# Two graph layers on one core: inputs laid out as they are loaded, the first loads and statistics reordered, one swish moved

**Trace summary.** One profiled execution on the slowest core, in us unless ns is written; L12 is line 12 of the kernel. 1 busy time (PEld: TensorE's weight loads), 2 busy tenths in 40 slices (PEclk: granted clock), 3 DMA queues, 4 the chain that ended last, 5 costly groups with the idle time before them and its releaser, 6 DMA issues.

```text
span 167.9 us, 2311 instructions
## 1 busy us (share of the span) xinstructions
PE 146.4 (87%) x841; PEld 113.6 (68%) x841; DVE 90.9 (54%) x241; ACT 62.8 (37%) x120; POOL 33.6 (20%) x58
## 2 busy tenths in 40 slices
PE   0049979899899999999699989879998999999991
PEld 0037747677678788887588645656787888888880
DVE  1585995999999920481252676784178240200310
ACT  3559222121111131441754770796389361000011
POOL 4199800000000400000302174777000000000000
PEclk9999999999999999999999999999999999999998
DMA  4999999999993300000024022301200000000033
GB/s 141 308 373 387 387 375 390 387 385 386 388 386 93 125 0 4 0 0 0 2 63 118 10 62 68 99 9 37 63 0 0 4 0 0 0 0 0 4 131 131
DMA packets 15169, 22.31 MB, mean 133 GB/s; under 512 B 1051, under 2 KB 5820, under 8 KB 15154
## 3 DMA queue, kind: packets, MB, share of 16 engines
q0 software_dynamic: 9184, 17.94, 37.9%
q1 hardware_dynamic: 5970, 4.18, 8.9%
HBM read 20.15 MB, written 2.10 MB: 133 GB/s over the span
## 4 chain that ended last, share of the span: by engine, by line
PE 64%; DMA 21%; ACT 5%; POOL 4%; DVE 3%; issue 2%; SPq 1%; DVEq 0%; ACTq 0%
DMA at_r<-adjT 17%; PE psB L1245 9%; PE psB L1246 9%; PE psA L998 8%; PE psA L997 8%; POOL at_r L371 4%; DMA x_sb<-x 4%; PE psB L1234 3%; PE psA L1234 3%; PE psB L966 3%; PE psB L967 3%; PE psA L1079 2%; PE psB L1196 2%; PE psB L1055 2%; PE psA L1210 1%
## 5 line engine op out<-in xcount | busy, mean ns | idle before, releaser
L966 PE MATMUL psB<-at_r,hi 128*128 128x512 f32 x64 | 28.5, 445 | 13.2 <-DVE lo L488 10.9
L512 DVE SCALAR_TENSOR_TENSOR odd<-at_r 128x2048 bf16<-128x2048 f32 x16 | 36.6, 2290 | 1.3
L967 PE MATMUL psB<-at_r,lo 128*128 128x512 f32 x64 | 26.5, 414 | 0.0
L997 PE MATMUL psA<-at_r,hi 128*128 128x512 f32 x64 | 26.1, 408 | 0.0
L966 PEld LDWEIGHTS psB<-at_r,hi 128*128 128x128 f32 x64 | 13.0, 203 | 19.2 <-DMA at_r<-adjT 16.2
L1245 PE MATMUL psB<-at_r,y_hi 128*128 128x512 f32 x64 | 25.2, 394 | 0.0
L998 PE MATMUL psA<-at_r,lo 128*128 128x512 f32 x64 | 25.0, 391 | 0.0
L1246 PE MATMUL psB<-at_r,y_lo 128*128 128x512 f32 x64 | 25.0, 390 | 0.0
L967 PEld LDWEIGHTS psB<-at_r,lo 128*128 128x128 f32 x64 | 12.9, 202 | 3.0 <-issue 0.5
L998 PEld LDWEIGHTS psA<-at_r,lo 128*128 128x128 f32 x64 | 12.1, 188 | 2.5 <-issue 0.2
L997 PEld LDWEIGHTS psA<-at_r,hi 128*128 128x128 f32 x64 | 12.0, 188 | 2.5 <-issue 0.2
(11 more groups left out here) (203 smaller groups left out, 218.9 us busy)
## 6 DMA issues: line engine op xcount, KB each, us to landing
at_r<-adjT POOLq DMA_DIRECT2D x16, 1024.0 KB, 19.7
x_sb<-x SPq DMA_DIRECT2D x4, 256.0 KB, 4.8
outT<-rt_sb SPq DMA_DIRECT2D x4, 256.0 KB, 2.7
rows<-xw_all SPq DMA_DIRECT2D x3, 256.0 KB, 2.3
rt_sb<-xT SPq DMA_DIRECT2D x1, 512.0 KB, 3.5
rows<-xw_all SPq DMA_DIRECT2D x2, 128.0 KB, 1.8
pattern_r<-pattern POOLq DMA_DIRECT2D x1, 256.0 KB, 3.1
plan_sb<-plan SPq DMA_DIRECT2D x1, 238.5 KB, 6.3
```

Of the source, the lines that this page charges most:

```text
L512: dve.scalar_tensor_tensor(odd, tile, 0.5, tile, ALU.is_gt, ALU.not_equal, accum_out=b.odd_sb[:, u:u + 1]).then_inc(s_odd, 1)
L966: pe.matmul(bank(4 + c % 2), hi0[:, t, :], rhs, start=(t == 0), stop=False)
L967: mm = pe.matmul(bank(4 + c % 2), lo0[:, t, :], rhs, start=False, stop=(t == T - 1))
L997: pe.matmul(bank(c), hi1[:, t, :], rhs, start=(t == 0), stop=False)
```

**Starting point.**

| what | before |
|---|---|
| time, median of 3 runs | 169.5 us (169.31 to 169.59) |
| the profiled execution's own time | 169.83 us |
| its span | 167.9 us |
| TensorE matmul busy | 146.4 us (87%) |
| VectorE busy | 90.9 us (54%) |
| ScalarE busy | 62.8 us (37%) |
| GpSimd busy | 33.6 us (20%) |
| adjT's queue (software_dynamic) | 9184 packets, 17.94 MB |
| x's queue (hardware_dynamic) | 5970 packets, 4.18 MB |
| HBM read, written | 20.15 MB, 2.10 MB |

**Task.**

```python
h = jnp.maximum(_layernorm(x, axis=-1), 0.0)
x1 = jax.nn.swish((adj @ h) @ W + b)
x2 = jax.nn.swish((adj @ x1) @ W + b)
x = x + x2
h = jnp.maximum(_layernorm(x, axis=-1), 0.0)
XW = h @ W1
s_col, s_row = XW @ a[0, :f], XW @ a[0, f:]
den = jnp.exp(leaky_relu(s_row[:, None] + s_col[None, :], 0.01))
num = adj @ den
att = jnp.where(num != 0, den / num, 0.0)
x = x + adj @ (att @ XW)
```

**Change tried.**

- The host lays `x` out so that each of the 128 partitions holds its 16 rows in one run, and `adjT` so that each unit is 1 MB in one piece, 8 KB for each partition. `at_r` in SBUF is laid out by chunk of columns and tile. The index column `KROW` and `PARTS` follow, for the gathers of rows out of `adjT`.
- Unit 0 is loaded in two halves with a semaphore each. Unit 1 and those behind it wait for the first block of x; before, unit 1 waited for the second and units 2 to 15 for the third.
- The five small constants are issued by ScalarE, before SyncE.
- VectorE takes up a block's scaling right behind its statistics, and normalises two tiles of block 0 (before, one); ScalarE takes the blocks in turn.
- `second_swish(2)` stands ahead of `turned(0)` and `turned(1)` on ScalarE; `second(0, 0)` stands ahead of `first(7)` on TensorE.

The diff, without the general path and the names of the buffers that follow from the layout:

```diff
-    at_r = b.at("at_r", [P, T, N], b.at_off, FP32R)
+    at_r = b.at("at_r", [P, C, T, CH], b.at_off, FP32R)
...
+    by_dve = (2, 1, 1, 1)
...
-    x_d = x.rearrange("(t p) f -> p t f", p=P)
-    at_d = adjT.rearrange("(t p) n -> p t n", p=P)
+    x_d = x.rearrange("p (t f) -> p t f", f=F)
+    at_d = adjT.rearrange("(u p) (q j) -> u p q j", p=P, q=Q)
...
             for c in range(C):
                 sp.dma_start(x_sb[:, part(c)], x_d[:, part(c)]).then_inc(s_x[c], 16)
-            for dst, src in ((b.w0_sb, W0), (b.b0_sb, b0), (b.b0c_sb, b0c), (b.war_sb, W1T), (b.a_sb, a1)):
-                sp.dma_start(dst, src).then_inc(s_ld, 16)
...
             def load(u):
                 c, a = divmod(u, Q)
-                cols = slice(c * CH, (c + 1) * CH)
-                pool.dma_start(at_r[:, part(a), cols], at_d[:, part(a), cols]).then_inc(s_unit[u], 16)
+                pool.dma_start(at_r[:, c, part(a)], at_d[u]).then_inc(s_unit[u], 16)
...
-            load(0)
-            pool.wait_ge(s_x[1], 16)
-            load(1)
-            pool.wait_ge(s_x[2], 16)
-            for u in range(2, T):
+            for i in range(2):
+                half = slice(i * Q // 2, (i + 1) * Q // 2)
+                pool.dma_start(at_r[:, 0, half], at_d[0][:, half]).then_inc(s_half[i], 16)
+            pool.wait_ge(s_x[0], 16)
+            for u in range(1, T):
                 load(u)
...
             def first_norm(c):
                 scales(c, part(c))
-                t = (c + 1) * Q - 1
-                normalise(h0_sb[:, t, :], t).then_inc(s_norm0, 1)
+                for t in tiles(c)[-by_dve[c]:]:
+                    done = normalise(h0_sb[:, t, :], t)
+                done.then_inc(s_norm0, 1)
...
             first_statistics(0)
+            first_norm(0)
             first_statistics(1)
-            first_norm(0)
+            first_low(0)
+            first_norm(1)
             first_statistics(2)
-            first_norm(1)
-            first_low(0)
+            first_low(1)
+            first_norm(2)
             first_statistics(3)
-            first_norm(2)
-            first_low(1)
+            first_low(2)
             first_norm(3)
-            first_low(2)
             first_low(3)
...
+            for dst, src in ((b.w0_sb, W0), (b.b0_sb, b0), (b.b0c_sb, b0c), (b.war_sb, W1T), (b.a_sb, a1)):
+                act.dma_start(dst, src).then_inc(s_ld, 16)
             act.preload_act_table_set("sqrt_and_others")
             act.wait_ge(s_const, 5)
-            first_std(0)
-            first_std(1)
-            first_features(0)
-            first_std(2)
-            first_features(1)
-            first_std(3)
-            first_features(2)
-            first_features(3)
+            for c in range(C):
+                first_std(c)
+                first_features(c)
...
             act.preload_act_table_set("silu_and_others")
+            second_swish(2)
             turned(0)
             turned(1)
-            second_swish(2)
             act.preload_act_table_set("sqrt_and_others")
...
             first(6)
+            second(0, 0)
             first(7)
-            second(0, 0)
             first_dense(1)
...
-        "x": x, "adjT": np.ascontiguousarray(adj.T), "W0": W0, "b0": b0.reshape(1, F), "W1": W1,
+        "x": np.ascontiguousarray(x.reshape(T, P, F).transpose(1, 0, 2)).reshape(P, T * F),
+        "adjT": np.ascontiguousarray(adj.T.reshape(C, Q, P, C, CH).transpose(3, 0, 2, 1, 4)).reshape(x.shape[0], -1),
+        "W0": W0, "b0": b0.reshape(1, F), "W1": W1,
```

More of the change, by code:

```diff
@@ L37, in columns @@
     return [slice(a, e) for a, e in zip(starts, starts[1:])] + [starts[-1]]
-IOTA, KIDX, SEG, M1, M2, CAPS, LOW, LIFTS, BOUNDS, SLOTID, OFFC, PARTS, QUADS, PLAN = columns(
-    NS, 16, 48, BLOCKS, BLOCKS, 3, 1, 2, 4, BLOCKS + 1, 3, 4, 2)
+IOTA, KIDX, SEG, M1, M2, CAPS, LOW, LIFTS, BOUNDS, SLOTID, OFFC, PARTS, QUADS, KROW, PLAN = columns(
+    NS, 16, 48, BLOCKS, BLOCKS, 3, 1, 2, 4, BLOCKS + 1, 3, 4, 2, 16)
 class Chain:
@@ L126, in build_fast @@
     score_w, row_w = b.w1x_sb[:, F:F + 2], b.w1x_sb[:, F + 1:F + 2].to_broadcast([F, P])
-    at_r = b.at("at_r", [P, T, N], b.at_off, FP32R)
-    at_bf = at_r.bitcast(BF16).rearrange("p t (n two) -> p t n two", two=2)[:, :, :, 1]
+    at_r = b.at("at_r", [P, C, T, CH], b.at_off, FP32R)
+    at_bf = at_r.bitcast(BF16).rearrange("p c t (n two) -> p c t n two", two=2)[:, :, :, :, 1]
     lo0 = b.slot("lo0", [P, T, F], 1, dtype=FP32R)
@@ L236, in build_fast @@
     s_pat = sem("s_pattern_loaded")
-    s_unit = [sem(f"s_unit{u}_loaded") for u in range(T)]
+    s_unit = [None] + [sem(f"s_unit{u}_loaded") for u in range(1, T)]
+    s_half = [sem(f"s_unit0_half{i}_loaded") for i in range(2)]
     s_odd = sem("s_unit_tested")
@@ L424, in _ @@
             pool.tensor_tensor(pay_sb[:, 0, 0, :], key_sb[:, 0, :], key_sb[:, 1, :], ALU.add).then_inc(s_key, 1)
-            parts = adjT.rearrange("n (c m) -> (n c) m", c=C)
+            parts = adjT.rearrange("r (q j) -> (r q) j", q=Q)
             def gather_rows(c):
@@ L505, in test @@
             def test(u):
-                dve.wait_ge(s_unit[u], 16)
+                if u == 0:
+                    for s in s_half:
+                        dve.wait_ge(s, 16)
+                else:
+                    dve.wait_ge(s_unit[u], 16)
                 if u > 0:
@@ L510, in test @@
                 c, a = divmod(u, Q)
-                tile = at_r.bitcast(FP32)[:, part(a), c * CH:(c + 1) * CH]
+                tile = at_r.bitcast(FP32)[:, c, part(a)]
                 dve.scalar_tensor_tensor(odd, tile, 0.5, tile, ALU.is_gt, ALU.not_equal,
@@ L545, in _ @@
             dve.wait_ge(s_later, 3 * 16)
-            for o in range(2):
-                dve.tensor_copy(pay_sb[:, o, 2, :], plan_sb[:, KIDX])
+            dve.tensor_copy(pay_sb[:, 0, 2, :], plan_sb[:, KIDX])
+            dve.tensor_copy(pay_sb[:, 1, 2, :], plan_sb[:, KROW])
             def residual(g):
@@ L668, in _ @@
             dve.wait_ge(s_resr, 1)
-            dve.scalar_tensor_tensor(indexr_sb[lead], resr_sb[lead, 1:2].to_broadcast([ROWS, C]), float(C),
+            dve.scalar_tensor_tensor(indexr_sb[lead], resr_sb[lead, 1:2].to_broadcast([ROWS, C]), 1.0,
                                      plan_sb[lead, PARTS], ALU.mult, ALU.add).then_inc(s_idxr, 1)
@@ L782, in first_features @@
                 act.wait_ge(s_rstd, c + 1)
-                for t in tiles(c)[:-1]:
+                for t in tiles(c)[:-by_dve[c]]:
                     done = act.activation(h0_sb[:, t, :], x_sb[:, t, :], ACT.Identity, bias=nbias[:, t:t + 1],
@@ L958, in first @@
                 c, a = divmod(u, Q)
-                pe.wait_ge(s_unit[u], 16)
+                if u > 0:
+                    pe.wait_ge(s_unit[u], 16)
                 if c == 0:
@@ L964, in first @@
                 for t in tiles(a):
-                    rhs = at_r[:, t, c * CH:(c + 1) * CH]
+                    if u == 0 and t % 2 == 0:
+                        pe.wait_ge(s_half[t // 2], 16)
+                    rhs = at_r[:, c, t, :]
                     pe.matmul(bank(4 + c % 2), hi0[:, t, :], rhs, start=(t == 0), stop=False)
@@ L991, in second @@
                 pe.wait_ge(s_lo1, a + 1)
-                pe.wait_ge(s_unit[c * Q + a], 16)
+                if c * Q + a > 0:
+                    pe.wait_ge(s_unit[c * Q + a], 16)
                 for t in tiles(a):
@@ L1079, in plain @@
                         mm = pe.matmul(bank(1)[c * SLOTS:(c + 1) * SLOTS, :], pq_bf[:, t, :],
-                                       at_bf[:, t, c * CH:(c + 1) * CH], start=(t == 0), stop=(t == T - 1))
+                                       at_bf[:, c, t], start=(t == 0), stop=(t == T - 1))
                 return mm
@@ L1243, in spread @@
                     pe.wait_ge(s_ylo, (n + 1) * Q)
-                rhs = at_r[:, t, n * CH:(n + 1) * CH]
+                rhs = at_r[:, n, t, :]
                 pe.matmul(bank(4 + n), y_hi[:, t, :], rhs, start=(t == 0 and n >= 2), stop=False)
@@ L1348, in build_general @@
     s_dve = sem("s_dve_chain")
-    x_d = x.rearrange("(t p) f -> p t f", p=P)
-    at_d = adjT.rearrange("(t p) n -> p t n", p=P)
+    x_d = x.rearrange("p (t f) -> p t f", f=F)
+    at_d = adjT.rearrange("(c a p) (q j) -> c p a q j", c=C, p=P, q=T // C)
     def general_sync(sp, needed):
@@ L1356, in general_sync @@
             sp.dma_start(x_sb, x_d).then_inc(s_ld, 16)
-            for t in range(T):
-                sp.dma_start(at_sb[:, t, :], at_d[:, t, :]).then_inc(s_adj, 16)
+            for u in range(T):
+                c, a = divmod(u, T // C)
+                sp.dma_start(at_sb[:, a * (T // C):(a + 1) * (T // C), c * CH:(c + 1) * CH], at_d[c, :, a]).then_inc(s_adj, 16)
             for c in range(C):
@@ L1564, in build @@
 def build(nc, x, adjT, W0, b0, W1, W1T, a1, upper, pattern, plan, b0c, xT, rows, outT):
-    b = buffers(nc, *x.shape)
+    b = buffers(nc, *rows.shape)
     s_flag = nc.alloc_semaphore("s_general_decided")
@@ L1577 @@
```

(10 more changed lines are left out.)

**Outcome.** Change in run time: -2.5%.

The changed kernel takes 165.61 us (median of 4 runs, 165.05 to 165.98) where the kernel before takes 169.55 us (169.31 to 169.83): a ratio of 0.975, with a 95% interval of 0.9718 to 0.9783. The profiled execution took 165.05 us, its span is 163.1 us (before 169.83 and 167.9 us); the pair of profiled executions is 0.8 us further apart than the medians.

The account below looks back on a forecast made before the run. The prediction took adjT's transfer to bound the kernel until 43 us, then TensorE. Waits 1.0, longer runs 1.0 and swish 1.4 sum to 3.4 us, from 169.5 to 166.1; it predicted 166.0 us, range 163.0 to 168.3.

Parts of the forecast that it names:

- The transfer of adjT binds the first stage: Until 43 us the transfer of adjT bounds the kernel, holding 27.96 us of the chain; TensorE work follows almost without a gap.
- 1.0 us from the removed waits of GpSimd on x: Early adjT stream: removing one GpSimd wait and easing another returns 0.9 us in 4 to 8 us, 1.0 us together.
- 1.0 us from the longer runs, bounded by 0 and 3: Stream from 8 to 43 us: longer runs of adjT and x raise the rate an estimated 3%, saving 1.0 us.
- 1.4 us from the swish ahead of two relu copies: Third chunk's swish on ScalarE: put ahead, it runs under the next product's matmuls, gaining nearly all of 1.41 us.
- TensorE starts 2 to 3 us earlier, worth nothing by itself while the stream binds: TensorE's start at 10.86 us: block 0 no longer behind block 1, so 2 to 3 us earlier, alone worth nothing.
- The way to slower: long runs crowd out other transfers: Units queued beside x delay its fourth block to near 24 us; early products wait, about 171 us; chance of slower 0.08.

**Why the prediction was right, and which of its terms were off.**

The main cause of the 3.94 us (169.55 to 165.61) is the layout of adjT in HBM: one run of 8 KB for each partition and unit in place of four of 2 KB raises the stream from 384 to 416 GB/s between 8 and 48 us. With the old layout of adjT put back alone the kernel took 167.69 us, 2.1 us more, at 386 GB/s. Whether it is the length of the run, or that a unit now lies in one piece, no run shows. The second cause is the place of one swish on ScalarE: put back alone, the kernel took 167.13 us, 1.5 us more. A condition goes with the first: the small constants, which TensorE needs at 16 us, must not be asked for behind x on SyncE when the runs are long.

- **The transfer of adjT binds the first stage.** Right. Before, the chain of waits left the transfer at 43.1 us; in the changed kernel it leaves at 20.5 us and stays with TensorE, as the forecast had said that TensorE could follow.
- **1.0 us from the removed waits of GpSimd on x.** This step failed: the waits cost next to nothing. The forecast took the 296 GB/s from 4 to 8 us for the price of those waits. Without them the stream carried 309 GB/s there; with both put back alone it carried 299, and the kernel took 165.34 us for 165.61, nothing slower. With the waits removed but adjT in its old layout it carried 301. What limits the stream in its first 8 us was not settled; the third block of x was there only at 7.1 us in the run with the waits put back.
- **1.0 us from the longer runs, bounded by 0 and 3.** The mechanism was right and the size too small: 2.1 us. The forecast had put the rate up by 3%, with no row behind that number; from 8 to 48 us it rose by 416/384 - 1 = 8%. The Trainium skill, DMA: Bandwidth & Descriptors, section "Why small descriptors are slow (HBM only)", gives a fixed overhead of about 3 cycles for each packet beside one for each 32 bytes; an estimate from that page is 67/64 against 259/256, 3.5% between 2 KB and 8 KB. This case's trace shows more than twice that, and the measurement decides.
- **1.4 us from the swish ahead of two relu copies.** Right: 1.5 us. The 1.41 us of the chain in which TensorE stood still were a good price because nothing else was due there: TensorE's next work was waiting for that swish alone.
- **TensorE starts 2 to 3 us earlier, worth nothing by itself while the stream binds.** It starts 1.5 us earlier (9.40 for 10.86 us). What released it last is no longer VectorE's subtraction, which ends at 9.04 us (before, 10.72), but the first half of unit 0; so the features came 1.7 us earlier, though the first block of x is used 1.1 us later than before (4.66 for 3.58 us). That block is used at 3.98 us with both layouts but the constants still issued behind x, and at 4.60 us with the constants issued beside it; so about 0.6 of the 1.1 us comes with the constants. That the start is worth little is borne out: with adjT in runs of 2 KB and all else as changed, less the 1.5 us of the swish, only 0.3 to 0.5 us are left (169.55 - 167.69 - 1.52 = 0.34, or 0.50 from the 169.71 us timed beside that run).
- **The way to slower: long runs crowd out other transfers.** Real, but it did not strike x, which the forecast feared for (the slowest block of x landed 6.8 us after its issue, before 8.7); it struck the small constants, which the forecast left out of the sum. With the two layouts alone in the kernel before, the constants stayed behind x on SyncE, the last of them was there 15.2 us after its issue, and the kernel took 171.52 us, 1.8 us slower than the kernel before timed beside it. With their issue moved to ScalarE and nothing else, it took 166.73 us. In the changed kernel the same move alone, undone, cost about 2.7 us (168.35, 166.58 to 168.76). The move makes their issue earlier and also takes them from behind x; which of the two counts was not taken apart. The price has three parts in the traces: TensorE's wait (2.1 and 2.8 us), the clock granted at 0.57 to 0.60 of full speed for the 4 us behind it, and VectorE's tests of the units, which begin 1 to 3 us later and then bind in the run of the layouts alone, where TensorE waits another 0.9 us behind them. The Trainium skill, DMA: Bandwidth & Descriptors, section "Queues, rings and completion order", says that each DMA engine takes its queues in turn and drains a whole packet of one before it goes to the next. The traces fit that: a 64 KB transfer issued by SyncE beside the stream lands after 12.8 us with runs of 8 KB and after 6.8 us with runs of 2 KB. In the profile's count each run is one packet: with the layouts alone adjT's queue carried 3040 packets for 9184, and the 6144 fewer are three for each of the 2048 runs of 8 KB. An estimate from the same counts, for the constants: they are 578 packets, 36 for each of the 16 DMA engines; if each has to let one packet of the stream go first, that is 11 us with packets of 8 KB at 416 GB/s, and 3 us with packets of 2 KB at 384 GB/s. The last of them was there 15.2 us (layouts alone) and 14.0 us (changed kernel) after its issue.

That the sum came out so near the measurement (166.0 forecast, 165.61 measured) is partly luck: one term was 1.0 us too large and another 1.1 us too small. The terms do not simply add: layouts and constants alone gave 2.7 to 2.8 us, and with the swish's 1.5 us that would be 165.2 to 165.3 us. The rest of the change (order of statistics, units in halves, waits, one product put ahead of a unit) thus gave 0.3 to 0.5 us beside the slow stream and takes 0.3 to 0.4 us beside the fast one. A stop of 0.73 us in TensorE at 32 us may be it. The product that now stands ahead of the last unit of the second chunk used to fill the time in which ScalarE copies that chunk, and the stop is in the traces of all kernels with the new order and in none of the three with the old. That order was not tried alone, and 0.4 us is within the spread of the changed kernel's runs, so this stays argued. The new layout of x was not undone alone, so its share is not shown.

**What to carry to other kernels.**

Where a long load binds, try a layout of its source in which each partition reads one run of several KB (here 8 KB for 2 KB, 8% more GB/s), and then look at every small transfer that is issued while the load is queued: it waits longer beside long runs, so ask for it first and not behind other loads on the same queue. A low rate in the first microseconds need not be the price of the waits that happen to stand there; put the waits back to see. A stop of an engine in the chain, between two instructions that are ready but for one producer, was worth its full length here: 1.41 us in the chain, 1.5 us measured.

**What was not expected of the hardware.**

- A longer run at the source makes its neighbours wait: 64 KB from SyncE landed 12.8 us after issue beside runs of 8 KB, 6.8 us beside runs of 2 KB, and 246.5 KB after 9.9 and 6.3 us, though the stream's own rate was higher.
- The layouts alone made the kernel slower by 1.1% (171.52 us) with a stream that was 7% faster (412 for 384 GB/s), for want of about 130 KB of constants; with these issued by ScalarE it was 1.7% faster than before (166.73 us).
- Behind a wait of 2.1 to 2.8 us for the constants TensorE's granted clock was 0.57 and 0.60 of full speed from 20 to 24 us; it stood at 0.50, the lower of its levels of 1.2 and 2.4 GHz, from 21 to 23 us in both traces. In the changed kernel, which had no such wait there, it was 1.00 in that stretch.
